# Window attention: the operations of a step in another order on TensorE, ScalarE and VectorE

## What was changed

On TensorE the output product (pair -1) and the scores (pair +1) come first in a step, then the norms (+2), the output projection (-3), and only then the projection to q, k and v (+3). On ScalarE the scaled copies of k (`kn`) open the step for pair +1 where they closed it for pair +2; the copies of v out of PSUM are made one step later (pair +2 in place of +3) and come next; the copies of q and k (`qk`, +3) move behind the exponential of the softmax. On VectorE the subtraction of the row maximum (`lm`) moves behind the division of the output (`rc`, `on`). No operation is added or dropped.

```diff
@@ TensorE
                 def emit(p):
-                    if p.has(2):
-
-                        p.wait("sq", 2)
-                        p.wait("rs", 1, 2, 1)
-                        nc.tensor.matmul(p_n[:, 0:256], same_head[:, :], sq[p.slot(2)][:, :], start=True, stop=True).then_inc(S["norm"], 1)
-                    if p.has(3):
-
-
-                        r = p.slot(3)
-                        p.wait("xT", 3)
-                        p.wait("v", 2)
-                        for j in range(2):
-                            nc.tensor.matmul(p_qkv[:, j, :], wqkv[:, C * j:C * (j + 1)], xT2[r][:, 0:P], start=True, stop=True)
...
                     if p.has(-1):
...
                         mm.then_inc(S["scores"], 1)
+                    if p.has(2):
+
+                        p.wait("sq", 2)
+                        p.wait("rs", 1, 2, 1)
+                        nc.tensor.matmul(p_n[:, 0:256], same_head[:, :], sq[p.slot(2)][:, :], start=True, stop=True).then_inc(S["norm"], 1)
                     if p.has(-3):
...
+                    if p.has(3):
+
+
+                        r = p.slot(3)
+                        p.wait("xT", 3)
+                        p.wait("v", 2)
...
+                        mm.then_inc(S["qkvp"], 1)
                     if p.has(-2):
@@ ScalarE
-                    if p.has(3):
-                        r = p.slot(3)
-                        vb = vbd[(p.u + 3) % PPS]
-                        p.wait("qkvp", 3)
+                    if p.has(1):
+                        r = p.slot(1)
                         p.wait("qkn", 1)
-                        p.wait("sq", 1)
-                        p.wait("outp", -4)
-                        nc.scalar.activation(qk[r][:, 0:P], p_qkv[:, 0, :], ACT.Identity, bias=consts[:, 0:1])
-                        nc.scalar.activation(qk[r][:, P:2 * P], p_qkv[:, 1, :], ACT.Copy).then_inc(S["qk"], 1)
-
+                        p.wait("scores", -1)
+                        for e in range(2):
+                            ins = nc.scalar.activation(kn[r][:, :, e, :], qkn[r][:, P:2 * P].rearrange("p (w k) -> p w k", w=2),
+                                                       ACT.Copy, scale=kscale[:, 1 + e:2 + e])
+                        ins.then_inc(S["kn"], 1)
+                    if p.has(2):
+                        vb = vbd[(p.u + 2) % PPS]
+                        p.wait("qkvp", 2)
+                        p.wait("outp", -5)
                         pv = p_qkv[:, 2:4, :].rearrange("p w (g k) -> p w g k", g=GRP)
...
                         nc.scalar.activation(pr[p.slot(0)][:, :], lm[p.slot(0)][:, :, :].rearrange("p h k -> p (h k)"), ACT.Exp).then_inc(S["prob"], 1)
+                    if p.has(3):
+                        r = p.slot(3)
+                        p.wait("qkvp", 3)
+                        p.wait("qkn", 1)
+                        p.wait("sq", 1)
+                        nc.scalar.activation(qk[r][:, 0:P], p_qkv[:, 0, :], ACT.Identity, bias=consts[:, 0:1])
+                        nc.scalar.activation(qk[r][:, P:2 * P], p_qkv[:, 1, :], ACT.Copy).then_inc(S["qk"], 1)
...
-                    if p.has(2):
-                        r = p.slot(2)
-                        p.wait("qkn", 2)
-                        p.wait("scores", 0)
-                        for e in range(2):
-                            ins = nc.scalar.activation(kn[r][:, :, e, :], qkn[r][:, P:2 * P].rearrange("p (w k) -> p w k", w=2),
-                                                       ACT.Copy, scale=kscale[:, 1 + e:2 + e])
-                        ins.then_inc(S["kn"], 1)
@@ VectorE
                         nc.vector.tensor_reduce(mx[q][:, :], lg[q][:, :, :], AX_X, ALU.max).then_inc(S["logit"], 1)
-                        p.wait("logit", 0, 3, 2)
-                        top = mx[q][:, :].rearrange("p (h o) -> p h o", o=1).to_broadcast([P, HEADS, 64])
-                        nc.vector.tensor_tensor(lm[q][:, :, :], lg[q][:, :, :], top, ALU.subtract).then_inc(S["logit"], 1)
                     if p.has(-1):
...
+                    if p.has(0):
+                        p.wait("logit", 0, 3, 2)
+                        top = mx[q][:, :].rearrange("p (h o) -> p h o", o=1).to_broadcast([P, HEADS, 64])
+                        nc.vector.tensor_tensor(lm[q][:, :, :], lg[q][:, :, :], top, ALU.subtract).then_inc(S["logit"], 1)
                     if p.has(4):
```

More of the change, by code:

```diff
@@ L472, in emit @@
                 def emit(p):
-                    if p.has(2):
-                        p.wait("sq", 2)
-                        p.wait("rs", 1, 2, 1)
-                        nc.tensor.matmul(p_n[:, 0:256], same_head[:, :], sq[p.slot(2)][:, :], start=True, stop=True).then_inc(S["norm"], 1)
-                    if p.has(3):
-                        r = p.slot(3)
-                        p.wait("xT", 3)
-                        p.wait("v", 2)
-                        for j in range(2):
-                            nc.tensor.matmul(p_qkv[:, j, :], wqkv[:, C * j:C * (j + 1)], xT2[r][:, 0:P], start=True, stop=True)
-                        for j in range(2):
-                            mm = nc.tensor.matmul(p_qkv[:, 2 + j, :], xT2[r][:, 64 * j:64 * j + P], wqkv[:, 2 * C:3 * C], start=True, stop=True)
-                        mm.then_inc(S["qkvp"], 1)
                     if p.has(-1):
@@ L519, in emit @@
                         nc.tensor.matmul(p_proj, oT[p.slot(-3)][:, :], wproj[:, :], start=True, stop=True).then_inc(S["proj"], 1)
+                    if p.has(3):
+                        r = p.slot(3)
+                        p.wait("xT", 3)
+                        p.wait("v", 2)
+                        for j in range(2):
+                            nc.tensor.matmul(p_qkv[:, j, :], wqkv[:, C * j:C * (j + 1)], xT2[r][:, 0:P], start=True, stop=True)
+                        for j in range(2):
+                            mm = nc.tensor.matmul(p_qkv[:, 2 + j, :], xT2[r][:, 64 * j:64 * j + P], wqkv[:, 2 * C:3 * C], start=True, stop=True)
+                        mm.then_inc(S["qkvp"], 1)
                     if p.has(-2):
```

## The program it belongs to

```python
qkv = x @ w_qkv + [q_bias, 0, v_bias]; qkv = roll(qkv, (-4, -4))
# 784 windows of 8 x 8 pixels, 8 heads of 16 channels
q = l2norm(q) * exp(scale); k = l2norm(k)
attn = softmax(q @ k.T + bias + shift_mask)
out = roll(attn @ v, (4, 4)) @ w_proj + b_proj
x = x + out
```

## Baseline

| what | before |
| --- | --- |
| median of 3 runs | 12082.38 us (12047.38 to 12111.47) |
| the profiled execution's own time | 12081.56 us |
| its span in the trace | 12079.8 us |
| mean granted TensorE clock over the span | 0.714 |
| first and last addition of bias and mask (L705), 392 of them | 1075.5 us and 3462.7 us |

### Its profile

How to read it: one execution, slowest core, us unless ns; L and a number is a source line. 1 busy time by engine, 2 the same in 40 slices (tenths; PEclk the granted TensorE clock), 3 DMA queues, 4 the chain that set the end, 5 groups by cost and what they waited for, 6 DMA issues and landing times. The chain is left out here.

```text
span 12079.8 us, 126431 instructions
## 1 busy us (share of the span) xinstructions
PE 5296.5 (44%) x29069; PEld 3105.6 (26%) x29069; DVE 5744.0 (48%) x15825; ACT 3763.6 (31%) x8936; POOL 6141.3 (51%) x6287
## 2 busy tenths in 40 slices
PE   0114777777749987733323233233332333323100
PEld 0113666666634545411101111111111111111000
DVE  9987888888877764411212112121121211211588
ACT  0013666766635553311212111111111111111233
POOL 0002444444422225557675666666666667666576
PEclk9756898889969997866656666666666666666555
DMA  0001111111112224422212222222221222222355
GB/s 19 0 0 44 33 33 33 34 32 36 32 70 59 61 66 122 123 54 44 44 33 45 34 46 40 35 46 37 39 43 32 44 42 37 43 35 44 129 222 217
DMA packets 1329871, 659.75 MB, mean 55 GB/s; under 512 B 1058703, under 2 KB 1246716, under 8 KB 1324796
## 3 DMA queue, kind: packets, MB, share of 16 engines
q1 hardware_dynamic: 1146428, 576.49, 17.5%
q0 software_dynamic: 183104, 80.22, 4.9%
HBM read 344.86 MB, written 313.71 MB: 55 GB/s over the span
## 5 line engine op out<-in xcount | busy, mean ns | idle before, releaser
L1843 POOL DMA_INDIRECT gr_rec<-rec,gr_idx x4096 | 3936.5, 961 | 2066.3 <-issue 1375.0
L1864 PE MATMUL gr_p_h<-gr_tT,gr_w 128*128 128x512 f32 x1568 | 1074.5, 825 | 3514.7 <-ACT gr_hT L1898 2391.4
L1963 DVE STREAM_TRANSPOSE gr_z<-gr_yb 128x2048 f32<-128x2048 f32 x98 | 226.5, 2311 | 4704.7 <-issue 2766.5
L1864 PEld LDWEIGHTS gr_p_h<-gr_tT,gr_w 128*128 128x128 f32 x1568 | 375.5, 259 | 4191.8 <-ACT gr_hT L1898 2634.5
L549 POOL TENSOR_TENSOR at_sq<-at_qk 128x256 f32<-128x256 f32 x392 | 262.9, 671 | 2211.6 <-ACT at_qk L591 2204.0
L1869 PE MATMUL gr_p_y<-gr_hT,gr_w 128*128 128x512 f32 x1568 | 928.6, 745 | 581.7 <-ACT gr_hT L1898 351.4
L1898 ACT ACTIVATE gr_hT<-gr_p_h,gr_b 128x512 f32<-128x512 f32 x784 | 522.1, 687 | 1948.8 <-remote 1475.1
L1903 ACT ACTIVATE gr_yb<-gr_p_y,gr_b 128x512 f32<-128x512 f32 x392 | 268.1, 687 | 2662.9 <-remote 1981.9
L1869 PEld LDWEIGHTS gr_p_y<-gr_hT,gr_w 128*128 128x128 f32 x1568 | 361.7, 238 | 1134.1 <-issue 742.1
L2138 POOL DMA_INDIRECT cb_a<-scan,cb_idx x392 | 520.3, 1327 | 141.7 <-issue 113.7
L1347 POOL DMA_INDIRECT adst<-co_rec,co_idx x448 | 422.0, 942 | 311.3 <-ACT co_rec L1382 170.7
(11 more groups left out here) (364 smaller groups left out, 12924.3 us busy)
## 6 DMA issues: line engine op xcount, KB each, us to landing
y<-gr_z SPq DMA_DIRECT2D x392, 256.0 KB
cb_y<-y SPq DMA_DIRECT2D x28, 3584.0 KB
gr_rec<-rec,gr_idx POOLq DMA_INDIRECT x4096
scan<-gr_out SPq DMA_DIRECT2D x64, 768.0 KB
at_xs<-in_x_win SPq DMA_DIRECT2D x56, 448.0 KB, 3.8
x<-at_x SPq DMA_DIRECT2D x56, 448.0 KB, 4.5
ff_x<-x SPq DMA_DIRECT2D x56, 448.0 KB, 3.2
x<-ff_x SPq DMA_DIRECT2D x784, 32.0 KB
```

Of the source, the lines that this page charges most:

```text
L1843: nc.gpsimd.indirect_dma_start(out=rec[s][:, j, :], out_offset=None, in_=rec_dram, in_offset=bass.IndirectOffsetOnAxis(ap=idx[s][:, j:j + ...
L1864: nc.tensor.matmul(p_h[m % 4][:, :], w1[:, P * m:P * (m + 1)], tT[b.k][:, :], start=True, stop=True).then_inc(S["hp"], 1)
```

## Measured

New time over old: 1.0363, so slower.

| | before | after |
| --- | --- | --- |
| median of 10 runs | 12072.86 us (12044.28 to 12111.47) | 12501.35 us (12477.02 to 12564.18) |
| ratio to before, 95% interval | | 1.0363 (1.034 to 1.0386) |
| span of the profiled execution | 12079.8 us | 12472.1 us |
| attention, first to last addition of bias and mask | 2387.2 us | 2837.0 us |
| a step between 1400 and 2900 us | 6.1 us | 7.3 us |

A forecast was written before the change was run, and what follows sets the result against it. The prediction took VectorE to set the attention's pace, except at TensorE's low clock. Waits won back, 32 us, against 49 us lost to the gap gave +17 us on the kernel before: 12100 us, range 11980 to 12230.

The forecast's parts named there:

- VectorE sets the pace: Attention: VectorE is fullest, 340 of 400 us busy, 5.2 of 6.1 us a step; the change leaves that work as it is.
- 97 us in all: VectorE's waits before normalised q and k and the reciprocal, 0.25 us a step over 392 steps; a third won, 32 us.
- a gap of about 0.7 us: TensorE stands idle before the output product while the transposed probabilities are copied to SBUF, about 0.7 us with the handover.
- That gap costs 49 us: TensorE in attention: about 70 steps at the low clock lose 0.7 us each; at the high clock VectorE-heavy steps hide it.
- The clock, taken as given: TensorE's mean clock of 0.90 puts a fifth of the attention, 480 us or about 70 steps, at the low level.
- The reciprocal, which was to be served earlier: VectorE in attention: the output product is issued first, so the reciprocal finds it earlier; its waits were 31.0 us in 244 steps.
- On the other side: Attention: VectorE paces even at the low clock, the gap costs nothing, 11990 us; faster by over 0.5% had chance 0.28.

## Looking back

### Why the prediction was wrong

The forecast was 12100 us, practically no change, with a range of 11980 to 12230; the kernel took 12501.35 us, 3.6% more.

The main cause: the product of the norms was moved behind the scores on TensorE. The scores wait for the bias addition of the same step, so the norms, then Ln and Exp on ScalarE, then the normalised q and k on VectorE hang on an addition that VectorE makes at the start of that step. VectorE, the engine that sets the pace, waits for a chain that it started itself: 237.5 us in 206 steps for Exp's result, where it had waited 26.8 us in 244. With the norms alone put back to the head, the attention went from 2837.0 to 2536.1 us (before: 2387.2); with the norms alone moved late in the kernel before, it went from 2387.2 to 2627.9 us.

Point by point. The prediction said that:

- VectorE sets the pace and all of the effect is in the attention: right. VectorE's waits and its slightly longer work account for the loss. Per step +1.04 us before the normalised q and k, +0.12 before the reciprocal, -0.09 before the residual addition, and 5.37 against 5.24 us of work give 1.20 us, where the step grew by 1.15 us.
- VectorE's waits before the normalised q and k and before the reciprocal, 97 us in all, shrink by a third, 32 us won: this is the step that failed. The chain was seen (the prediction said that the norms, and with them the normalised q and k, now stand behind the scores and this step's bias addition) but no time was put on it. The waits did not shrink from 0.25 us a step, they grew to 1.41. In a step of the trace after, bias addition, scores, norms, Ln and Exp take 3.48 us from the start of the first to the start of the normalised q and k, where VectorE has 2.69 us of work to cover them: 0.79 us of waiting in that step. In the mean over 206 steps it was 1.16 us, which against 0.12 us before is about 410 us over 392 steps.
- The output product follows the transposes with a gap of about 0.7 us: right as an effect on TensorE; its idle time before the output product rose from 16.7 us in 244 steps to 153.1 us in 206, 0.74 us a step.
- That gap costs 49 us, because a fifth of the stretch is at the low clock, where nothing hides it: not borne out as a cost of its own. With the norms put between the output product and the scores the gap stayed, 0.88 us a step, and the attention was 24 us shorter than with the norms at the head, where TensorE idled 0.49 us a step in front of them instead. The clock, taken as given, did not stay: it is at 1.2 or 2.4 GHz, and a mean of 0.80 puts two fifths of the stretch at the lower level where it had been one fifth at 0.90. With two products of constants in the gap the clock was 0.88. That agrees with the Trainium skill, page "TensorE: Matmul & The Clock Gate", section "What's actually happening", by which the throttled state is the default and the engine's activity releases it. The attention was 101 us shorter with them, and the chain with it: VectorE's wait before the normalised q and k fell from 1.16 to 0.86 us a step.
- On the other side, VectorE might keep the pace and nearly all of its waits go, 11990 us: no trace shows it. The reciprocal, which was to be served earlier, waits longer (0.25 against 0.13 us a step); it was itself moved forward by a subtraction, 0.7 us. With the norms at the head, putting that subtraction back ahead of it took its wait from 0.60 to 0.34 us a step.

Beside the norms, about 130 to 150 us are left, and they stay with the other moves. With the norms first, moving the subtraction back too gave only 17 us. There VectorE waits 0.34 us a step before the reciprocal, TensorE 0.58 us for GpSimd's squares, and ScalarE, before it copies q and k for those squares, 0.87 us for the q, k, v products. That points to the late place of these products on TensorE, but no run put them back, so which move is behind the rest is open.

### What to carry to other kernels

In a software pipeline whose operations in a step belong to different items, an operation inherits every wait of what stands ahead of it on its engine. Before moving one, write down the chain that starts and ends on the engine that sets the pace, add its durations with their handovers, and compare it with that engine's own work between the two ends: if the chain is longer, the difference is paid in nearly every step (here in 190 of 206). Work that was computed a step ahead (here the norms at the head of TensorE's program) is cover; moving it behind an operation that waits for this step's first result throws the cover away, even where TensorE itself has time to spare.

### What the runs showed of the hardware

TensorE's granted clock fell with the change from 0.90 to 0.80, and was 0.88 with a filler of two products of constants in the gap before the output product, by which the attention got 101 us shorter. That gap alone does not set it: the clock was 0.86 with the gap at 0.88 us a step (norms ahead of the scores) and 0.84 with a gap of 0.10 us (norms late in the kernel before).

An operation of VectorE with two inputs from SBUF, the product with the accumulated sum (`junk`), got longer when it started while GpSimd's squaring ran. Of the kernel with the norms first and the subtraction back (timeline):

```profile
2412.65 0.61 POOL L549 TENSOR_TENSOR at_sq<-at_qk 128x256 f32<-128x256 f32 x1 [5.36 <-ACT at_qk L615]
2412.76 0.65 DVE L747 CUSTOM_DVE_ANT_0 at_junk<-at_x,at_wr 128x128 f32<-128x128 f32 x1
...
2418.34 0.29 DVE L747 CUSTOM_DVE_ANT_0 at_junk<-at_x,at_wr 128x128 f32<-128x128 f32 x1
...
2418.60 0.61 POOL L549 TENSOR_TENSOR at_sq<-at_qk 128x256 f32<-128x256 f32 x1 [1.16 <-ACT at_qk L615]
```

The same product takes 0.65 us when it starts inside the squaring, ending 0.15 us after it, and 0.29 us when it starts 0.26 us ahead of it; its mean was 401 ns there and 292 ns in the kernel before. The Trainium skill, page "SBUF — State Buffer", section "SBUF: two separate sides", says that the two engines share a pair of ports as an exclusive lock, held for a whole instruction, when VectorE reads two SBUF inputs; the trace agrees. An order thus also chooses which operations meet.

In the kernel after, ScalarE's idle time before Ln was put down in 43 steps to "remote", 139.5 us in all: no engine of the core that the profile shows released it. What it is stays open.
